# Grouped-query inputs normalised on ScalarE, projection weights in four loads, expert products ahead of the gates

**Profiler page.** One profiled execution on the slowest core, in us unless ns is written; L12 is line 12 of the kernel. 1 busy time (PEld: TensorE's weight loads), 2 busy tenths in 40 slices (PEclk: granted clock), 3 DMA queues, 4 the chain that ended last, 5 costly groups with the idle time before them and its releaser, 6 DMA issues. The chain is left out here.

```text
span 2776.1 us, 40770 instructions
## 1 busy us (share of the span) xinstructions
PE 2451.1 (88%) x15041; PEld 1558.2 (56%) x15041; DVE 1886.2 (68%) x3196; ACT 1329.5 (48%) x1854; POOL 1058.7 (38%) x673
## 2 busy tenths in 40 slices
PE   6587979949999999999999985769999999999878
PEld 2345858835444444444444423348778778877657
DVE  2324359968888888888888824666866766676443
ACT  0112225511777777777777770334444444444211
POOL 0000017722667676777767670131331232133000
PEclk9697989965999999999999996879999999999989
DMA  9372216788243524364352002010000000000012
GB/s 285 82 178 67 88 39 199 215 174 107 40 63 54 66 40 63 48 78 57 47 70 30 31 27 72 13 51 6 19 24 18 9 21 24 6 18 13 31 44 72
DMA packets 183144, 179.72 MB, mean 65 GB/s; under 512 B 110905, under 2 KB 163240, under 8 KB 179647
## 3 DMA queue, kind: packets, MB, share of 16 engines
q1 hardware_dynamic: 182986, 177.61, 30.4%
HBM read 134.58 MB, written 42.42 MB: 64 GB/s over the span
## 5 line engine op out<-in xcount | busy, mean ns | idle before, releaser
L1279 DVE TENSOR_REDUCE qa_rmax<-qa_pa 128x1 f32<-128x500 f32 x1344 | 823.0, 673 | 142.7 <-PE qa_pa L1181 140.4
L1323 ACT ACTIVATE qa_e<-qa_pb,qa_lnb 125x896 f32<-125x896 f32 x768 | 732.7, 1006 | 231.7 <-PE qa_pb L1213 230.6
L1151 POOL CAST qa_r<-qa_e 125x1792 f16<-125x1792 f32 x384 | 646.7, 1688 | 326.4 <-ACT qa_e L1323 325.0
L1181 PE MATMUL qa_pa<-k_operand,q_operand 48*128 48x500 f32 x1536 | 538.1, 459 | 50.5 <-DMA k_operand<-k_dram 26.9
L1181 PEld LDWEIGHTS qa_pa<-k_operand,q_operand 48*128 48x128 f32 x1536 | 259.4, 196 | 355.5 <-DVE qa_rmax L1279 297.0
L1213 PE MATMUL qa_pb<-q_operand,k_operand 50*125 50x448 f32 x1536 | 401.7, 409 | 4.3 <-ACT qa_e L1323 4.2
L1225 PE MATMUL qa_pv<-qa_e,qa_ones 125*32 125x448 f32 x3072 | 371.3, 555 | 0.9 <-POOL qa_r L1151 0.9
L1647 PE MATMUL ga_ps<-ga_w,ga_ctp 128*125 128x512 f32 x1152 | 298.3, 405 | 11.9 <-DVE ga_ctp L1785 11.9
L1617 POOL TENSOR_TENSOR ga_rstd<-ga_ss,halfneg 125x4 f32<-125x4 f32 x96 | 96.7, 1007 | 513.3 <-DVE ga_ss L1838 511.5
L1647 PEld LDWEIGHTS ga_ps<-ga_w,ga_ctp 128*125 128x125 f32 x1152 | 207.1, 187 | 60.3 <-issue 16.2
L1213 PEld LDWEIGHTS qa_pb<-q_operand,k_operand 50*125 50x125 f32 x1536 | 194.2, 185 | 40.8 <-ACT qa_e L1323 26.1
(11 more groups left out here) (376 smaller groups left out, 3262.1 us busy)
## 6 DMA issues: line engine op xcount, KB each, us to landing
k_operand<-k_dram SPq DMA_DIRECT2D x192, 187.5 KB, 6.8
k_dram<-kv_kT SPq DMA_DIRECT2D x96, 250.0 KB, 3.2
ctxT<-in_ctxT SPq DMA_DIRECT2D x16, 750.0 KB, 17.3
ga_ct<-in_ctxT SPq DMA_DIRECT2D x32, 375.0 KB, 3.2
m0cN<-in_ctx SPq DMA_DIRECT2D x8, 1344.0 KB
m1cN<-in_ctx SPq DMA_DIRECT2D x8, 1344.0 KB
L1w<-in_L1w SPq DMA_DIRECT2D x28, 384.0 KB
v_dram<-kv_kv SPq DMA_DIRECT2D x24, 448.0 KB
```

The lines of the kernel that those rows point to most:

```text
L1151: pool.tensor_copy(r[:, at:at + 4, :], e[:, at:at + 4, :]).then_inc(sem["qa_rounded"], 1)
L1181: last = pe.matmul(pa[:, SLOTS[n % 3], 0:SEG], qop[p:p + PART, hd % QBUF, at:at + 128], kop[p:p + PART, hd % KBUF, u * SEG:(u + 1) * SEG], ...
L1279: dve.tensor_reduce(rmax[:, h // 2 % 2, t, col:col + 1], pa[:, SLOTS[n % 3], 0:SEG], AX.X, ALU.max)\
L1323: act.activation(e[:, at:at + 2, :], pb[0:CH, bank:bank + 2, 0:TQ], ACT.Exp, bias=lnb[0:CH, :])\
```

**Old kernel.**

- time, median of 3 runs: 2782.13 us (2778.09 to 2784.78)
- profiled execution, its own time: 2777.89 us
- span of its profile: 2776.1 us
- mean granted TensorE clock: 0.929
- busy: PE / DVE / ACT / POOL: 88% / 68% / 48% / 38%

**Reference program.**

```python
# L3 attention: 16 query heads, 4 key/value heads, head size 128
q = (x @ wq).reshape(B, L, NUM_HEADS, HEAD_DIM)
k = (x @ wk).reshape(B, L, NUM_KV_HEADS, HEAD_DIM)
v = (x @ wv).reshape(B, L, NUM_KV_HEADS, HEAD_DIM)
q = rms_norm(q, q_norm_w)
k = rms_norm(k, k_norm_w)
...
q = q * cos + rotate_half(q) * sin
k = k * cos + rotate_half(k) * sin
...
return out @ wo
# L3 experts (L0, L1, L2 alike, with other sizes and gates)
scores = jax.nn.softmax(xf @ gate_w, axis=-1)
weights, indices = jax.lax.top_k(scores, TOP_K)
y = jnp.zeros_like(xf)
for e in range(N_EXPERTS):
    coef = jnp.sum(weights * (indices == e), axis=-1)
    h = jax.nn.silu(xf @ w1[e]) * (xf @ w3[e])
    y = y + coef[:, None] * (h @ w2[e])
```

**Patch.** In the grouped inputs, ScalarE normalises with one scaled copy for each head (20 a tile), into a doubled buffer; the rotation runs in two groups (heads 0 to 7, and 8 to 19) with the next tile's sum of squares between them, without the two one-element copies; TensorE makes tile t+2 before it transposes tile t, and ScalarE's order shifts with it. The projection loads its weights in four DMAs of four heads, each with a semaphore. In the expert stages with float32 weights, the hidden products of the first two chunks stand ahead of TensorE's wait for the gates; the logits and transposed gates lie in other PSUM banks for that.

```diff
-        logits = psw[:, 0, 0, 0:NT * ER].rearrange("p (t e) -> p t e", t=NT)
-        gps = psw[0:3 * G, 1, 0, 0:TOK // 2].bitcast(BF16)
+        logits = psw[:, 0, 2, 0:NT * ER].rearrange("p (t e) -> p t e", t=NT)
+        gps = psw[0:3 * G, 1, 2, 0:TOK // 2].bitcast(BF16)
...
+            if not low:
+                for c in range(min(2, chunks)):
+                    hidden_of(c)
+            pe.wait_ge(sig["ex_parts"].sem, sig["ex_parts"].at(1))
+            for t in range(NT):
+                last = pe.transpose(gps[:, t * 128:(t + 1) * 128],
+                                    parts[:, t, :, :].rearrange("p n g -> p (n g)"), core.ident_b[:, :])
+            last.then_inc(sig["ex_gatesT"].sem, 1)
+            pe.wait_ge(sig["ex_consts"].sem, sig["ex_consts"].at(2))
+
+            for c in range(min(2, chunks)):
+                if low:
+                    hidden_of(c)
+                gates_of(c)
...
-            hidden(0)
             for c in range(chunks):
-                if c + 1 < chunks:
-                    hidden(c + 1)
+                if 2 <= c + 1 < chunks:
+                    hidden_of(c + 1)
+                    gates_of(c + 1)
                 down(c)
...
             make(0)
+            make(1)
             for t in range(NT):
-                if t + 1 < NT:
-                    make(t + 1)
-                pe.wait_ge(sig["gi_rotated"].sem, sig["gi_rotated"].at(t + 1))
+                if t + 2 < NT:
+                    make(t + 2)
                 for c in range(HA // 4):
                     n = t * (HA // 4) + c
+                    pe.wait_ge(sig["gi_rotated"].sem, sig["gi_rotated"].at(2 * t + 1 + (4 * c >= HG // 2)))
...
+            def normalise(t):
+                act.wait_ge(sig["rstd_ready"].sem, sig["rstd_ready"].at(t + 1))
+                if t >= 2:
+                    act.wait_ge(sig["gi_rotated"].sem, sig["gi_rotated"].at(2 * (t - 1)))
+                for lo, hi in halves:
+                    for h in range(lo, hi):
+                        ins = act.activation(n_[:, t % 2, h, :, :].rearrange("p a d -> p (a d)"), raw[:, t % 2, h, :],
+                                             ACT.Copy, scale=rstd[:, t % 2, h:h + 1])
+                    ins.then_inc(sig["normed"].sem, 1)
+
             square(0)
+            normalise(0)
+            square(1)
             for t in range(NT):
                 if t + 1 < NT:
-                    square(t + 1)
+                    normalise(t + 1)
+                if t + 2 < NT:
+                    square(t + 2)
...
+            def variance(t):
                 dve.wait_ge(sig["squared"].sem, sig["squared"].at(t + 1))
                 link(dve.tensor_reduce(var[:, :], sq[:, :, :], AX.X, ALU.add))
-                link(dve.tensor_scalar(var[:, :], var[:, :], 1.0 / HDG, RMS_EPS, ALU.mult, ALU.add))
-                dve.tensor_copy(tmp[:, 0, 0, 0:1], var[:, 0:1]).then_inc(sig["var_ready"].sem, 1)
-                dve.wait_ge(sig["rstd_ready"].sem, sig["rstd_ready"].at(t + 1))
-                dve.tensor_tensor(n_[:, :, :, :].rearrange("p h a d -> p h (a d)"), raw[:, t % 2, :, :],
-                                  spread(rstd[:, :], 2, HDG), ALU.mult).then_inc(sig["normed"].sem, 1)
...
+                dve.tensor_scalar(var[:, :], var[:, :], 1.0 / HDG, RMS_EPS, ALU.mult, ALU.add)\
+                   .then_inc(sig["var_ready"].sem, 1)
+
+            def rotate(t, half):
+                lo, hi = halves[half]
+                dve.wait_ge(sig["normed"].sem, sig["normed"].at(2 * t + half + 1))
...
+            variance(0)
+            for t in range(NT):
+                rotate(t, 0)
+                if t + 1 < NT:
+                    variance(t + 1)
+                rotate(t, 1)
...
-            sp.dma_start(wo[:, :, :], dram["L3_wo"]).then_inc(sig["lin_w"].sem, 16)
+            for j in range(4):
+                sp.dma_start(wo[:, j * part:(j + 1) * part, :], dram["L3_wo"][:, j * part:(j + 1) * part, :])\
+                  .then_inc(loaded[j].sem, 16)
...
-            pe.wait_ge(sig["lin_w"].sem, sig["lin_w"].at(16))
             for t in range(NT):
                 for h in range(HG):
+                    if t == 0 and h % part == 0:
+                        pe.wait_ge(loaded[h // part].sem, loaded[h // part].at(16))
```

More of the change, by code:

```diff
@@ L532, in _, with hidden_of @@
             last.then_inc(sig["ex_logits"].sem, 1)
[L533 to L540, removed]
+            def hidden_of(c):
                 loaded(pe, c)
-                if c == 0:
-                    pe.wait_ge(sig["ex_gates"].sem, sig["ex_gates"].at(1))
                 if c >= 2:
@@ L556, in hidden, with gates_of @@
                                   start=((k, x, y) == passes[0]), stop=((k, x, y) == passes[-1]))
+            def gates_of(c):
+                if c == 0:
+                    pe.wait_ge(sig["ex_gates"].sem, sig["ex_gates"].at(1))
                 pe.matmul(psw[:, c % 2, 2, 0:B * S], rep[:, c % RING, :], tok(gT[:, :]),
                           start=True, stop=True).then_inc(sig["ex_hidden"].sem, 1)
+            if not low:
[11 more added lines that the diff above has]
+                gates_of(c)
             def down(c):
@@ L1379, in stage_grouped_inputs @@
         var = sb("var", [128, HA], F32)
-        rstd = sb("rstd", [128, HA], F32)
-        n_ = sb("n", [128, HA, 2, HALF], F32)
+        rstd = sb("rstd", [128, 2, HA], F32)
+        n_ = sb("n", [128, 2, HA, 2, HALF], F32)
         rot = sb("rot", [128, 2, HA, 2, HALF], F32)
@@ L1388, in stage_grouped_inputs @@
         block = st.enter_context(nc.Block())
-        kinds = ((0, 0, HG), (1, HG, HA))
+        halves = ((0, HG // 2), (HG // 2, HA))
         @block.sync
@@ L1443, in square @@
                 if t >= 2:
-                    act.wait_ge(sig["normed"].sem, sig["normed"].at(t - 1))
+                    act.wait_ge(sig["normed"].sem, sig["normed"].at(2 * (t - 1)))
                 act.activation(raw[:, t % 2, :, :], ps[:, :, :], ACT.Copy).then_inc(sig["copied"].sem, 1)
@@ L1470, in _ @@
                 pool.wait_ge(sig["var_ready"].sem, sig["var_ready"].at(t + 1))
-                pool.tensor_tensor(rstd[:, :], var[:, :], core.halfneg[:, 0:HA], ALU.pow)\
+                pool.tensor_tensor(rstd[:, t % 2, :], var[:, :], core.halfneg[:, 0:HA], ALU.pow)\
                     .then_inc(sig["rstd_ready"].sem, 1)
@@ L1484, in _ @@
             dve.wait_ge(sig["gi_tables"].sem, sig["gi_tables"].at(1))
-            for t in range(NT):
+            def variance(t):
                 dve.wait_ge(sig["squared"].sem, sig["squared"].at(t + 1))
                 link(dve.tensor_reduce(var[:, :], sq[:, :, :], AX.X, ALU.add))
-                link(dve.tensor_scalar(var[:, :], var[:, :], 1.0 / HDG, RMS_EPS, ALU.mult, ALU.add))
-                dve.tensor_copy(tmp[:, 0, 0, 0:1], var[:, 0:1]).then_inc(sig["var_ready"].sem, 1)
-                dve.wait_ge(sig["rstd_ready"].sem, sig["rstd_ready"].at(t + 1))
-                dve.tensor_tensor(n_[:, :, :, :].rearrange("p h a d -> p h (a d)"), raw[:, t % 2, :, :],
-                                  spread(rstd[:, :], 2, HDG), ALU.mult).then_inc(sig["normed"].sem, 1)
-                dve.wait_ge(sig["normed"].sem, sig["normed"].at(t + 1))
-                r = rot[:, t % 2, :, :, :]
-                for i, lo, hi in kinds:
+                dve.tensor_scalar(var[:, :], var[:, :], 1.0 / HDG, RMS_EPS, ALU.mult, ALU.add)\
+                   .then_inc(sig["var_ready"].sem, 1)
@@ L1497, in _ @@
+            def rotate(t, half):
+                lo, hi = halves[half]
+                dve.wait_ge(sig["normed"].sem, sig["normed"].at(2 * t + half + 1))
+                if t >= 2:
+                    dve.wait_ge(sig["turned"].sem, sig["turned"].at((HA // 4) * (t - 1)))
+                r, n = rot[:, t % 2, :, :, :], n_[:, t % 2, :, :, :]
+                for i, first, end in ((0, lo, min(hi, HG)), (1, HG, hi)):
+                    if first >= end:
+                        continue
                     for a in range(2):
-                        ins = dve.tensor_tensor(r[:, lo:hi, a, :], n_[:, lo:hi, a, :],
-                                                spread(by[:, i, 0, a, :], 1, hi - lo), ALU.mult)
@@ L1500, in _ @@
-                        ins = dve.tensor_tensor(tmp[:, lo:hi, a, :], n_[:, lo:hi, 1 - a, :],
-                                                spread(by[:, i, 1, 1 - a, :], 1, hi - lo), ALU.mult)
+                        dve.tensor_tensor(r[:, first:end, a, :], n[:, first:end, a, :],
+                                          spread(by[:, i, 0, a, :], 1, end - first), ALU.mult)
+                        ins = dve.tensor_tensor(tmp[:, first:end, a, :], n[:, first:end, 1 - a, :],
+                                                spread(by[:, i, 1, 1 - a, :], 1, end - first), ALU.mult)
@@ L1502, in _ @@
                 link(ins)
-                dve.tensor_tensor(r[:, :, 0, :], r[:, :, 0, :], tmp[:, :, 0, :], ALU.subtract)
```

(17 more changed lines are left out.)

**Effect.** Change in run time: -0.83%.

The changed kernel takes 2755.88 us (median of 4 runs, 2754.51 to 2757.41) against 2780.11 us before (4 runs, 2775.23 to 2784.78): a ratio of 0.9917, interval 0.9897 to 0.9936, which is 18 to 29 us saved. The profiled execution took 2754.68 us.

A forecast was written before the change was run, and what follows sets the result against it. The prediction took three separate serial chains, not an engine at its limit, to bound the changed stretches. Inputs 9, projection 4.5 and experts 9 us were summed to 22 us, from 2782 to 2760 us, between 2752 and 2769.

The forecast's parts named there:

- Three separate serial chains: Grouped inputs, output projection and experts: each a serial chain rather than an engine at its limit; together 22 us saved.
- Experts, forecast 9 us: Expert stages: products of two chunks made in TensorE's idle time behind the router; 3.3 us saved twice, 2.5 us in the first.
- The give-back: Second and last expert stages: TensorE stays cold longer, so down and the third chunk give back about 2 us.
- Projection, forecast 4.5 us: Output projection: a quarter of the weights lands in about 4 us, later quarters faster than cold TensorE uses them; 4.5 us saved.
- Grouped inputs, forecast 9 us: Grouped inputs: steady period falls from 18.7 to about 16 us a tile and the last tail shortens; about 9 us saved.
- the small activation: Grouped inputs: ScalarE normalises in 20 small activations, estimated at 0.22 us each, 4.4 us a tile.
- the product's 2.83 us taken off VectorE: Grouped inputs: the normalising product moves to ScalarE, leaving VectorE about 12 us of work a tile instead of about 15.
- The rival: Grouped inputs: small activations of 0.6 us or more stretch the period to some 27 us, kernel 2795 us; slower given 0.03.

**Why the prediction was right.**

The forecast was 2760 us, 22 us less than before; the kernel took 2755.9 us, 24.2 us less. Three separate serial chains got shorter, as forecast, and the main cause of the outcome is the largest of them: hidden products of the experts made while TensorE waits for the router. With only the expert stages put back, the kernel took 2766.1 us, 10.2 us more. The mechanism was right for the experts and the projection; for the grouped inputs it was partly wrong.

**Experts, forecast 9 us: right.** The reasoning was that the products of two chunks leave the path behind the gates (in the last stage of the trace before, 4.82 us for the first, at the low clock, and 2.67 us for the second), and that a TensorE at the low clock for longer gives back about 2 us. In the last stage the first down products start 6.0 us earlier behind VectorE's copy of the router's logits (13.19 us against 19.22). They then take 3.78 us instead of 1.99, and the third chunk's products 3.35 us instead of 2.82: 2.3 us given back. Putting the stages back cost 2.7, 3.9 and 3.4 us, forecast as 2.5, 3.3 and 3.3. The traces before and after alone show 12.7 us for these stages. Most of the 2.7 us between is the clock's moment: with the old expert code put back, the first chunk's 12 products took 4.0 us in the second and last stages, and 4.8 us in the kernel before, whose granted clock rose later behind their start. With a single chunk ahead of the gates the kernel took 2760.0 us, 4.1 us more: the second chunk's products, 4.85 us at the low clock, came back onto the path, and about 1.6 us of the last stage's 2.3 is theirs once a later logits' copy is taken off.

The give-back is the clock. The granted clock in stretches of 4 us of the changed kernel's last expert stage (columns: busy time and instructions of PE, PEld, DVE, ACT and POOL, then PEclk, DMA share and GB/s):

```profile
2656.00:2660.00 4.00, 2.69 (x13) 2.12 (x11) 3.77 (x7) 0.00 (x0) 0.00 (x0) 0.98 0.00 0
2660.00:2664.00 4.00, 1.26 (x6) 0.36 (x6) 1.97 (x10) 0.59 (x2) 0.00 (x0) 0.87 0.00 0
2664.00:2668.00 4.00, 2.68 (x6) 2.18 (x7) 3.59 (x6) 1.42 (x3) 0.00 (x0) 0.50 0.00 0
2668.00:2672.00 4.00, 4.00 (x16) 3.20 (x14) 0.00 (x0) 0.00 (x0) 0.00 (x0) 0.77 0.32 102
2672.00:2676.00 4.00, 4.00 (x20) 3.51 (x20) 1.85 (x3) 1.06 (x2) 0.00 (x0) 1.00 0.20 44
```

Behind the products made during the router's work the granted clock is at 2.4 GHz (0.98). TensorE then idles 3.2 us and works only in bits, and the clock is at 1.2 GHz (0.50) in the stretch in which the down products start, at 2665.32. It is back at 2.4 GHz (1.00) from 2672 us on.

**Projection, forecast 4.5 us: right.** TensorE starts 3.67 us behind the first of four issues; with one load put back it started 8.21 us behind it, and the stage took 4.1 us and the kernel 4.4 us more. The later quarters cost almost nothing: the 256 matmuls spread from 29.52 to 30.02 us. The Trainium skill, "Perfetto Trace Analysis", section "DMA Optimizations", says that splitting a transfer may let part of it start sooner and, where the DMA engines are generally idle, the whole task end sooner. The trace agrees: in the 4 us up to the first issue the DMA engines' busy share was 0.00, and the stage ended 4.1 us sooner than with one load.

**Grouped inputs, forecast 9 us: too large, and for a partly wrong reason.** The stage lost 5.6 us between the two traces and took 5.9 us more when it alone was put back. The mis-sized term of the sum is the small activation: I put 0.22 us on each, 4.4 us a tile, and gave a copy of 2560 elements in 2.31 us as its source. That copy's rate gives 0.12 us for 128 elements, so the row carries neither the 0.22 nor the true price. The trace shows 386 ns each and 5.95 us for 20, a pitch of 0.29 us. ScalarE's round of normalise, copy and square, closed over VectorE's sum and GpSimd's root, then sets a period of 17.65 us where 16 was forecast; the 1.55 us too few on the activations is nearly all of that difference. The Trainium skill, "ScalarE: Activation LUTs", section "What ACT_TABLE_LOAD costs", gives an activation 186 ns plus 0.833 ns an element, 93 ns more for each pointer operand (here the scale, one value for each partition), and an overlap of about 93 ns between neighbours. The estimate by that page for 128 elements and a pointer scale is 386 ns; the trace agrees, with its median of 386 ns.

The reason was wrong in this: I counted the product's 2.83 us taken off VectorE as the gain. I named VectorE's wait of 3.65 us a tile for GpSimd's root, but gave no price to the place of the next tile's variance, which ends that wait. With the product back on VectorE, split over the two groups of heads, the kernel was faster, not slower: 2750.4 us, and the stage 89.3 us instead of 95.4. With the next tile's sum of squares then moved behind both groups of the rotation, the stage took 100.6 us, as before the change, and VectorE again waited 14.6 us in four tiles for GpSimd's root. So what shortens the stage is that the variance of the next tile stands between the two groups, so that the root, 3.5 us alone and 5.0 us there, runs while VectorE does the second; this is worth 11.4 us with the product on VectorE (with it on ScalarE no run measures it). Moving the product to ScalarE gave 6.1 us of that back.

**The rival, a kernel that gets slower through ScalarE.** It said that small activations of 0.6 us would stretch the period to 27 us. The mechanism was real, since ScalarE does close the round, but the activations come every 0.29 us. An estimate from the measured round (17.65 us less 5.95, plus 20 of 0.6 us) is 23.7 us even at that price, and not 27.

**How near the number is, and why.** Put back one by one, the stages of the experts, the inputs and the projection got 10.0, 5.9 and 4.1 us longer: 20.0 us, inside the 18 to 29 us of the timed difference. The forecast's closeness is partly luck: the 9 us for the inputs was too large by 3, and the measured 24.2 us lies 4.2 us above these terms. In the traces 2.7 us of that stand between the kernel before and the one with its expert stages put back, whose expert code is the same; the rest has no cause shown. The whole kernel's medians, put back one by one, add up to 24.0 us (10.2, 9.4 and 4.4), but 3.5 us of the 9.4 for the inputs lies outside their stage.

**What to carry to other kernels.**

- When an engine waits for a small remote operation (here 3.5 us of GpSimd), put the next tile's producer between two halves of the current tile's work: with the work on its old engine this was worth 11 us of a 100 us stage. Moving the work to another engine in many small instructions can cost more than it frees; price the small instruction by its own pitch, not by the rate of a large one.
- Work that doesn't depend on a decision (routing, gates) belongs in the wait for it, for as many buffers as there are; what follows may run at the lower clock (2.3 us given back here), so count that before you book the gain.
- Cut both traces at the same marks and compare stages. Stretches that nothing touched differed here too (the 1310 us between the second and the third expert stage by up to 5.5 us over the kernels), and the second expert stage with the same code by up to 1.9 us, so an experiment with one part put back is read best at its own stage.

**What the runs showed of the hardware.**

GpSimd's root of 20 columns took longer where it started under a VectorE product with two inputs. With VectorE idle behind it, it took 3.53 us. In the changed kernel, starting with about 0.5 us of a 0.68 us product left, it took 3.90 us. In the kernel with the normalising product back on VectorE, starting under a product of 1.75 us, it took 4.97 us:

```profile
1754.20 1.75 DVE L1507 TENSOR_TENSOR gi_n<-gi_raw,gi_rstd 128x1536 f32<-128x1536 f32 x1
1754.37 4.97 POOL L1483 TENSOR_TENSOR gi_rstd<-gi_var,halfneg 128x20 f32<-128x20 f32 x1 [8.14 <-DVE gi_var L1501]
...
1755.99 0.69 DVE L1517 TENSOR_TENSOR gi_rot<-gi_n,gi_by 128x512 f32<-128x512 f32 x1
1756.60 0.68 DVE L1519 TENSOR_TENSOR gi_tmp<-gi_n,gi_by 128x512 f32<-128x512 f32 x1
```

The 1.44 us added is about what was left of the product (it ends 1.58 us behind the root's start). The Trainium skill, "SBUF — State Buffer", section "SBUF: two separate sides", says that of a VectorE instruction with two SBUF inputs and a GpSimd instruction that reads SBUF the one that starts first holds the port pair that they share for the whole instruction, and the other is blocked. The root behind a product agrees, with the 1.44 us. VectorE behind the root doesn't: its two-input products of 512 elements took 0.68 to 0.69 us while the root was still going, as they do with GpSimd idle, so the root did not hold VectorE off to its end; the measurement decides. No run here tells why.
